# Three graph layers take 169, 182 and 182 columns of source rows from one-hot products with a table in three bf16 parts

## What was changed

Layers 0 and 3 get looked-up columns too, and layer 1 gets more: 13 in each period of 112 columns instead of 10, over 13 periods in layer 0 (the first has none) and 14 in layers 1 and 3. That is 169, 182 and 182 columns. The one-hots are bf16 instead of f32, and the table is split into three bf16 parts whose sum is the f32 value (the upper half of the word, the rounded rest, and what is then left), so a group of nodes takes three bf16 products that add up in PSUM instead of one f32 product. VectorE makes the parts in seven chunks: for layer 0 among the moments ahead of the layer, for layers 1 and 3 after the keys are parted and before the first step. Layers 0 and 3 look up 65 values a row (the 64 features and the far score), layer 1 looks up 64. SyncE fetches one column of 50 instead of 46. By these lists, GpSimd gathers 1344, 1341 and 1328 columns instead of 1510, 1380 and 1507. ScalarE's columns stay as they were. In layer 0 the space of X holds the third part and the one-hots, so x is loaded into X at the end of the layer by SyncE, ahead of the store of the special rows, and no longer at the kernel's start.

```diff
-        LOOK_AT = (6, 20, 30, 48, 62, 72, 80, 90, 100, 108)
+        LOOK_AT = (6, 14, 24, 32, 40, 48, 58, 66, 74, 82, 92, 100, 108)
+        LOOKING, LOOK_FROM, LOOK_WIDE = (0, 1, 3), {0: 1, 1: 0, 3: 0}, {0: D + 1, 1: D, 3: D + 1}
...
-            sp.dma_start(X[:, 0:NB - 1, :],
-                         A["x"][0:(NB - 1) * P, :].rearrange("(b p) f -> p b f", p=P)).then_inc(x_loaded, 16)
...
+                if c < len(PARTS) and PARTS[c][0] == 1:
+                    split_nodes[0](PARTS[c][1])
...
-        SP_STRIDE, SP_FIRST = {0: 46, 1: 46, 2: 64, 3: 46}, {0: 2, 1: 0, 2: 1, 3: 0}
+        SP_STRIDE, SP_FIRST = {0: 50, 1: 50, 2: 64, 3: 50}, {0: 2, 1: 0, 2: 1, 3: 0}
...
-        LOOKING = (1,)
...
-                looks = [LOOK_PERIOD * q + a for q in range(PERIODS) for a in LOOK_AT] if l in LOOKING else []
+                looks = [LOOK_PERIOD * q + a for q in range(LOOK_FROM[l], PERIODS) for a in LOOK_AT] if l in LOOKING else []
...
+                    if l == 0:
+                        sp.wait_ge(padded, 1)
+                        sp.dma_start(X[:, 0:NB - 1, :],
+                                     A["x"][0:(NB - 1) * P, :].rearrange("(b p) f -> p b f", p=P)).then_inc(x_loaded, 16)
+                        sp.dma_start(X[0:LASTN, NB - 1, :], A["x"][(NB - 1) * P:, :]).then_inc(x_loaded, 16)
                     sp.wait_ge(tail["kept"], layer)
                     sp.dma_start(sums[l][SPECIAL:SPECIAL + P, :], special[:]).then_inc(tail["stored"], 16)
...
+                    def split(g):
+
+                        at = lambda a: a[:, g * SPLIT:(g + 1) * SPLIT, :]
+                        hi, mid, lo = (at(a) for a in thirds)
+                        whole = at(Z)[:, :, 0:LW] if l == 0 else at(X)
+                        at_bank = 6 if l else 1
+                        rest = banks[:, at_bank * 512:at_bank * 512 + SPLIT * LW].rearrange("p (b f) -> p b f", f=LW)
+                        if l == 3:
+                            V.tensor_copy(hi[:, :, 0:D], at(X_halves)[:, :, :, 1])
+                            tl(V.tensor_copy(hi[:, :, D], at(far_halves)[:, :, 1]))
+                            V.tensor_tensor(rest[:, :, 0:D], whole, hi[:, :, 0:D], ALU.subtract)
+                            tl(V.tensor_tensor(rest[:, :, D], far[:, g * SPLIT:(g + 1) * SPLIT], hi[:, :, D], ALU.subtract))
+                        else:
+                            tl(V.tensor_tensor(rest, whole, hi, ALU.subtract))
+                        tl(V.tensor_copy(mid, rest))
+                        tl(V.tensor_tensor(lo, rest, mid, ALU.subtract))
...
                     if looks:
-                        if looked_no == 0:
-                            part_keys()
+                        part_keys()
+                        if l:
+                            for g in range(NB // SPLIT):
+                                split(g)
                         for i in range(HOT_RING):
                             heat_up(i)
...
-                        order = [(0, far_score), (1, weigh(0)), (1, weigh(1)), (0, leaky)]
+                        order = [(0, look_up), (0, far_score), (1, weigh(0)), (1, weigh(1)), (0, leaky)]
...
+                    if l == 0:
+                        V.memset(X[:, NB - 1, :], 0.0).then_inc(padded, 1)
...
                         for g in range(LG):
                             n = -(-(NB - g) // LG)
-                            mm = PE.matmul(bank_of(i)[:, 0:n * LW], hots[:, i % HOT_RING, g, :],
-                                           nodes_at[:, g::LG, 0:LW], start=g == 0, stop=g == LG - 1,
-                                           skip_group_check=True)
+                            for t, third in enumerate(thirds):
+                                mm = PE.matmul(bank_of(i)[:, 0:n * LW], hots[:, i % HOT_RING, g, :],
+                                               third[:, g::LG, :], start=g == 0 and t == 0,
+                                               stop=g == LG - 1 and t == 2, skip_group_check=True)
```

More of the change, by code:

```diff
@@ L196, in build @@
         padded = sem("padded")
-        LOOK_AT = (6, 20, 30, 48, 62, 72, 80, 90, 100, 108)
+        LOOK_AT = (6, 14, 24, 32, 40, 48, 58, 66, 74, 82, 92, 100, 108)
         LOOK_PERIOD, N_AT = 8 * HEAD, len(LOOK_AT)
         PERIODS = W // LOOK_PERIOD
-        LOOKS = PERIODS * N_AT
-        LG, LR = 16, 7
+        LOOKING, LOOK_FROM, LOOK_WIDE = (0, 1, 3), {0: 1, 1: 0, 3: 0}, {0: D + 1, 1: D, 3: D + 1}
+        LG, HOT_RING, SPLIT = 16, 3, 14
         late_ids = sbt(top, "late_ids", [P, 64], I32)
@@ L214, in build @@
         work = sbt(layer0, "work", [P, 2 * CHUNK * 2 * D])
+        X_bf = X[:].rearrange("p b f -> p (b f)").bitcast(BF16)
+        e2_bf = e2_raw[:].bitcast(BF16)
+        far = e2_raw[:, 0:NB]
         now, prior = work[:, 0:W], work[:, W:2 * W]
@@ L537, in setup_sync @@
             sp.dma_start(e2_all, A["e2"].rearrange("(p k) e -> p k e", p=EP)).then_inc(e2_in, 16)
-            sp.dma_start(X[:, 0:NB - 1, :],
-                         A["x"][0:(NB - 1) * P, :].rearrange("(b p) f -> p b f", p=P)).then_inc(x_loaded, 16)
-            sp.wait_ge(padded, 1)
-            sp.dma_start(X[0:LASTN, NB - 1, :], A["x"][(NB - 1) * P:, :]).then_inc(x_loaded, 16)
             sp.wait_ge(consts.sem, 1)
@@ L564, in signs_vector @@
             link = lambda ins: make.link(dve, ins)
-            V.memset(X[:, NB - 1, :], 0.0).then_inc(padded, 1)
             V.memset(sign[:, 7:8], -1.0).then_inc(minus, 1)
@@ L1030, in build @@
         PARTS = [(i, g) for i in range(2) for g in range(NB // CHUNK)]
+        split_nodes = []
         def moments_vector(dve):
@@ L1221, in build @@
         byte_view = lambda a: a.bitcast(mybir.dt.uint8)
-        LOOKING = (1,)
-        HOT_RING = 3
         sp_rows_in = Turns([sem(f"sp_rows_in{i}") for i in range(8)], 16 * P)
@@ L1310, in edge_layer @@
                 if looks:
-                    looked_no = LOOKING.index(l)
-                    keys_turned, keys_kept = (again(n, 1, 1) if looked_no == 0 else None for n in ("multiplied", "placed_row"))
+                    LQ, LW = PERIODS - LOOK_FROM[l], LOOK_WIDE[l]
+                    look_bits = buf("look_bits", [P, 3, LQ, N_AT])
+                    look_keys = buf("look_keys", [P, LQ, N_AT])
+                    look_rows = buf("look_rows", [P, 2, P])
+                    part_group = buf("part_group", [P, LG])
+                    keys_turned, keys_kept = (again(n, 1, 1) for n in ("multiplied", "placed_row"))
                     heat, match, pick, spread_key = (again(n, 1, N_LOOK) for n in ("filled", "multiplied", "placed_row", "flipped"))
-                    hots = got[:].rearrange("p b f -> p (b f)")[:, 0:HOT_RING * LG * P].rearrange(
-                        "p (v g e) -> p v g e", v=HOT_RING, g=LG)
                     bank_of = lambda i: ps[4 + i % 4]
-                    nodes_at, LW = X, D
+                    packed = lambda a, i: a[:, i * NB * LW:(i + 1) * NB * LW].rearrange("p (b f) -> p b f", f=LW)
+                    in_got = got[:].rearrange("p b f -> p (b f)").bitcast(BF16)
+                    ring_at = lambda a: a.rearrange("p (v g e) -> p v g e", v=HOT_RING, g=LG)
+                    if l == 0:
+                        halves = in_got[:, 0:2 * NB * TW].rearrange("p (b f t) -> p b f t", f=TW, t=2)
+                        thirds = [halves[:, :, 0:LW, 1], halves[:, :, 0:LW, 0], packed(X_bf, 0)]
+                        hots = ring_at(X_bf[:, 2 * NB * D - HOT_RING * LG * P:])
+                    elif l == 1:
+                        halves = X_bf.rearrange("p (b f t) -> p b f t", f=D, t=2)
+                        thirds = [halves[:, :, :, 1], packed(in_got, 0), packed(in_got, 1)]
+                        hots = ring_at(buf("hots", [P, HOT_RING * LG * P], BF16)[:])
+                    else:
+                        lows = buf("lows", [P, NB * LW], BF16)
+                        thirds = [packed(in_got, 0), packed(in_got, 1), packed(lows[:], 0)]
+                        hots = ring_at(e2_bf[:, 2 * E2 * EK - HOT_RING * LG * P:])
                 cols_by_pool = lambda s: G - sum(c // G == s for c in alone)
@@ L1362, in edge_layer @@
                 nothing = lambda eng: None
+                keys_parted, nodes_split = [], []
                 def edge_gpsimd(pool):
-                    if looks and looked_no == 0:
+                    if looks:
                         GP.iota(part_group[:], [[P, LG]], base=0, channel_multiplier=1,
@@ L1485, in edge_vector @@
                 def edge_vector(dve):
+                    tl = lambda ins: tail_chain.link(dve, ins)
+                    def split(g):
[9 more added lines that the diff above has]
+                            tl(V.tensor_tensor(rest[:, :, D], far[:, g * SPLIT:(g + 1) * SPLIT], hi[:, :, D], ALU.subtract))
+                        else:
+                            tl(V.tensor_tensor(rest, whole, hi, ALU.subtract))
+                        tl(V.tensor_copy(mid, rest))
```

(27 more changed lines are left out.)

## What the kernel has to compute

```python
# layer 0: attention over moments (softmax over the edges of a dst), message z[src] + edge part
z = h @ W_fc.T
a = z[src] @ blk[0] + z[dst] @ blk[K] + ...       # one score an edge
w = softmax of leaky(a) over the edges of dst
out0 = segment_sum(w * (z[src] + ez), dst)
# layer 1: plain sum
out1 = segment_sum(x[src], dst)
# layer 2: gated attention over edges of src, with an MLP and a GRU
# layer 3: softmax attention with one score an edge
e = leaky_relu(concat([h[src], h[dst]]) @ W.T + b)
out3 = segment_sum(h[src] * softmax of e over dst, dst)
# after each: x = layernorm(x + out)
```

## Where the time went without the edit

| what | value |
|---|---|
| time, median of 3 (lowest to highest) | 11128.93 us (11117.29 to 11131.5) |
| the profiled execution: time / span | 11123.58 us / 11121.6 us |
| PE, PEld busy | 3996.8 us (36%), 2859.9 us (26%) |
| DVE busy | 6082.0 us (55%) |
| ACT busy | 2820.8 us (25%) |
| POOL busy | 7896.3 us (71%) |
| row gathers of layers 0, 1, 3 (L1390, POOL) | 4356 in the trace, 4125.2 us busy, 1343.1 us idle before |
| queue q1 (SyncE's) | 417730 packets, 228.59 MB, 7.4% of 16 engines' span |

### One profiled run, no edit

One profiled execution on the slowest core, in us unless ns is written; L12 is line 12 of the kernel. 1 busy time (PEld: TensorE's weight loads), 2 busy tenths in 40 slices (PEclk: granted clock), 3 DMA queues, 4 the chain that ended last, 5 costly groups with the idle time before them and its releaser, 6 DMA issues. The chain is left out here.

```text
span 11121.6 us, 124941 instructions
## 1 busy us (share of the span) xinstructions
PE 3996.8 (36%) x16666; PEld 2859.9 (26%) x16666; DVE 6082.0 (55%) x14382; ACT 2820.8 (25%) x4042; POOL 7896.3 (71%) x8185
## 2 busy tenths in 40 slices
PE   3222343343000000098889823666666520000000
PEld 2211232333000000055555512555555420000000
DVE  9999989885333233443434323777777642322223
ACT  1165555552111111122222210111111221111111
POOL 0177777776777777777777767777777667777776
PEclk8555555555555555599999966888888755555555
DMA  7011111012222222222222212333333212222222
GB/s 236 12 15 15 14 15 15 8 14 59 61 59 59 59 57 59 52 58 56 58 55 60 57 45 56 88 88 89 89 89 89 57 33 58 58 56 58 56 58 51
DMA packets 746157, 631.31 MB, mean 57 GB/s; under 512 B 516194, under 2 KB 573691, under 8 KB 744293
## 3 DMA queue, kind: packets, MB, share of 16 engines
q0 software_dynamic: 261472, 229.27, 12.7%
q1 hardware_dynamic: 417730, 228.59, 7.4%
q10 hardware_dynamic: 66112, 165.46, 4.0%
HBM read 317.77 MB, written 304.83 MB: 56 GB/s over the span
## 5 line engine op out<-in xcount | busy, mean ns | idle before, releaser
L1390 POOL DMA_INDIRECT l_rows<-table,l_sources x4356 | 4125.2, 947 | 1343.1 <-issue 1325.4
L706 POOL DMA_INDIRECT e_rows<-in_rec,base x1472 | 1493.0, 1014 | 951.9 <-DMA base<-sid 501.7
L1390 POOL DMA_INDIRECT l_pair<-table,l_slab x1545 | 1482.3, 959 | 477.9 <-issue 455.4
L1838 PE MATMUL banks<-X,got 128*128 128x384 f32 (+1 forms) x4480 | 1541.4, 504 | 1.5 <-DVE got L1554 1.5
L1844 PE MATMUL banks<-ident,l_kept 128*65 128x128 f32 (+2 forms) x4 | 1.9, 464 | 3796.0 <-DVE junk L1743 3796.0
L1694 DVE TENSOR_TENSOR_SCAN l_totals<-l_factor,banks 128x510 f32<-128x510 f32 (+3 forms) x672 | 752.4, 1161 | 813.2 <-ACT banks L1883 812.3
L876 PE MATMUL banks<-marks 125*128 125x98 bf16 x3200 | 623.2, 366 | 1264.0 <-DVE marks L858 1264.0
L1672 DVE TENSOR_TENSOR banks<-l_rows,banks 128x476 f32<-128x476 f32 x448 | 425.5, 995 | 1184.9 <-ACT banks L1867 1184.9
L1838 PEld LDWEIGHTS banks<-X,got 128*128 128x128 f32 x4480 | 862.1, 195 | 613.0 <-issue 132.7
L1844 PEld LDWEIGHTS banks<-ident,l_kept 128*65 128x65 f32 (+2 forms) x4 | 0.7, 171 | 3797.8 <-DVE junk L1743 3797.8
L429 DVE COPY_PREDICATED area<-banks,area 128x2048 f32<-128x2048 int32 x342 | 869.5, 2598 | 0.2
(11 more groups left out here) (339 smaller groups left out, 7999.6 us busy)
## 6 DMA issues: line engine op xcount, KB each, us to landing
l_rows<-table SPq DMA_DIRECT2D x8448, 0.3 KB
l_rows<-table ACTq DMA_DIRECT2D x6784, 0.3 KB
l_rows<-table,l_sources POOLq DMA_INDIRECT x4356
l_rows<-table SPq DMA_DIRECT2D x4352, 0.2 KB
late_rows<-in_rec SPq DMA_DIRECT2D x4096, 0.1 KB
sums<-l_kept ACTq DMA_DIRECT2D x112, 476.0 KB
sums<-l_kept SPq DMA_DIRECT2D x224, 231.0 KB, 3.3
sums<-l_kept ACTq DMA_DIRECT2D x112, 462.0 KB
```

Source lines behind the costliest of these rows:

```text
L706: GP.indirect_dma_start(e_rows[:, u, g, :], None, A["rec16"], bass.IndirectOffsetOnAxis(e_ids[:, s * G16 + g:s * G16 + g + 1], 0)).then_in ...
L1390: GP.indirect_dma_start(pair[:, u, g, 0:D] if gated else rows[:, u, g, :], None, table[l], bass.IndirectOffsetOnAxis(at, 0)).then_inc(rows ...
L1838: mm = PE.matmul(bank_of(i)[:, 0:n * LW], hots[:, i % HOT_RING, g, :], nodes_at[:, g::LG, 0:LW], start=g == 0, stop=g == LG - 1, skip_grou ...
```

## Measured

The kernel now needs 0.99% less time.

The changed kernel takes 11013.99 us (median of 4, 11010.92 to 11019.2), beside 11123.88 us of the kernel before (median of 4). The ratio is 0.9901, 95% interval 0.9884 to 0.9919: about 110 us less.

A forecast was written before the change was run, and what follows sets the result against it. The prediction took ScalarE to bound layers 0 and 3 and GpSimd's gathers to set layer 1, with looks barely fitting. Its sum was 11129 - 5 - 15 - 45 + 35 = about 11100 us, range 10990 to 11260.

The forecast's parts named there:

- SyncE in layer 1: Layer 1: the prediction had no term for SyncE's stride and counted only GpSimd's 39 spared gathers, taken as 45 us.
- The forecast of 45 us: Layer 1: 39 spared gathers at 1.248 us are 49 us; with 182 looks barely fitting 1674 us, 45 was taken.
- ScalarE as the limit of layers 0 and 3: Layers 0 and 3: ScalarE, at 16.1 us a step against GpSimd's 16.8, keeps most of 479 us from arriving.
- Layer 3: Layer 3: some 70 us of GpSimd time lost, 55 us of setup ahead of ScalarE's first step, net gain 15 us.
- Layer 0: Layer 0: gains about 5 us, against 20 us for split and keys and some 15 us exposed from loading X.
- TensorE's looks: Layer 1: three bf16 passes take 8.4 us a look, against 11.2 us for four f32 passes.
- The way to the slow side: Layer 1: looks of 10.5 us make 1911 us instead of 1722, time near 11330; slower by over 0.2%: 0.32.

## Review

### Why the prediction was right, and where a step of it missed

The prediction said 11100 us, in a range of 10990 to 11260 that holds the measured 11014, and "faster" as the likeliest side. It forecast a gain of 29 us; 110 were measured. That the range holds this is in part luck: about half of the gain comes from a term that the sum does not have. Point by point:

- **The main cause of the measured outcome is SyncE in layer 1, and this step the prediction missed.** It took GpSimd for the engine that ends layer 1, put the layer's gain at 39 spared gathers, 45 us, and gave no term to SyncE's fetching one column of 50 instead of one of 46. Measured are 95.5 us. In the kernel before, SyncE issued single rows all through layer 1, 0.409 us a row, and its 34 columns ended 63 us after GpSimd's last gather had begun. With SyncE fetching one column of 50 as the only change, the old kernel takes 11076.7 us, 45 less, and its layer 1 is 49.0 us shorter; with everything changed but SyncE left at one column of 46, the kernel takes 11111.8 us (ratio to before 0.9993, interval 0.9983 to 1.0003), no gain clear of the noise. So about half of layer 1's 95.5 us is SyncE's share alone. The other half comes with the extra looks (columns whose rows TensorE takes from one-hot products): beside the old kernel with SyncE at 50, GpSimd makes 42 gathers fewer, and the layer falls from 1896.6 to 1850.1 us, 46.5 (42 gathers at 1.248 us are 52). This half can only be had once SyncE no longer ends last. The forecast of 45 us was about right for that half, but with SyncE at 46 the looks did not bring it. The Trainium skill, in "Perfetto Trace Analysis", section "What DMA-bound means", names this case: a kernel can be bound by the sequencer that issues transfers, whose track is then solid with them. The trace agrees: 538 transfers of SyncE in 220.10 us.
- **ScalarE as the limit of layers 0 and 3: held.** The argument was 32 single-row transfers in 10.5 us of a step of 16.1 to 16.5 us, and VectorE waiting for ScalarE rather than for rows. Layer 0 makes 85 steps in 1400 us before and after, though GpSimd makes 166 fewer gathers in the layer; in that stretch it makes 92 fewer, 115 us at 1.248 us each, and has a new wait of 135.5 us for VectorE. Halving ScalarE's fetches in these two layers took another 368 us off (10646.1 us), and leaving the looks of both layers out added only 16 us (11029.9 us).
- **Layer 3: held, a little small.** A net gain of 15 us was forecast, 22.1 were measured. The setup ahead of ScalarE's first step (the split of the table, the keys, the first look) was put at 55 us; ScalarE's first instruction of the layer comes 64.4 us after the layer's first gather, 24.4 before, so it is about 40. The steps then gained some 62 us where 70 were forecast.
- **Layer 0: the direction held, the sizes were too large.** The setup was put at 20 us and the load of x ahead of the special rows' store at 15, against a gain of 5: 30 us lost. Measured are 6.6 us from the first gather to that of the ends (ScalarE's first weights come about 12 us later in the layer), and 5.5 us between the gather of the ends and that of the sums, where the load of x now stands: 12.1.
- **TensorE's looks: held.** 8.4 us a look of 64 values were forecast for layer 1, worked out from the f32 looks; 8.21 were measured for a look of 65 values in layer 3. The way to the slow side, 10.5 us a look because weight loads and products do not overlap, did not come about. The Trainium skill, in "TensorE: Matmul & The Clock Gate", section "Back-to-back issue gap", gives N / 2.4 + 2.5 ns as the gap of an isolated product at full clock, 168 ns for 398 columns, and about 131 ns a product at 512 columns for a stream of weight loads and products. The trace is such a stream and shows 8.21 us / 48 = 171 ns at 398 columns and a granted clock of 1.00, so here it is the first figure that fits, and the measurement decides.

### What to carry to other kernels

Where several engines fetch parts of the same work, give each its own sum, columns times cost of one, and compare it with the stretch: here SyncE's 34 columns of layer 1 at 52 us were longer than GpSimd's 1380 gathers, and ScalarE's 16.1 to 16.5 us a step in layers 0 and 3 about as long as GpSimd's 16.8 (13.5 gathers at 1.248), although the page showed GpSimd at 71% and ScalarE at 25%. An engine that issues many small transfers counts as idle; its idle time "issue" and the x32 lines of its timeline are its real load. Taking work from one of several engines in balance gains only up to the next, so the shares of all of them have to be set again: the looks of layers 0 and 3 were worth 16 us as long as ScalarE's share stayed, and halving that share in the kernel that has these looks took 368 us more.

### What the hardware showed that was not expected

A single-row transfer costs its issuer about the same on both engines: SyncE 220.10 / 538 = 0.409 us a row; ScalarE 10.53 us for the 32 of one step of layer 3, and with the 2.3 us before each such burst in its timeline (from the end of the exponential to the first transfer) 0.40 us. In layer 1 of the kernel before, a column of 128 single rows is 1769.6 / 34 = 52 us of SyncE's time, while one gather of a column keeps GpSimd 1.25 us. The row is little longer in layer 3 (264 bytes instead of 256), and SyncE's cost hardly differs: 312 rows in 130.08 us, 0.417 us a row.

VectorE's one-hots cost the same in either type: 2280 ns for 128 x 2048 values in f32 before and 2280 in bf16 after. The smaller type paid on TensorE alone: the three bf16 products that replace each f32 product took 8.21 us a look together (layer 3, granted clock 1.00 during that look), where the f32 products took 11.2 us a look (layer 1 of the kernel before, granted clock 0.95 from 4900 to 6300 us).
